# Three row-split attentions inside a four-layer kernel: key and query loads for two groups at a time, masks written in place, fills on another queue, extra units moved behind the values

## The chip, the cores and the metric

One core of one Trainium2 chip runs the whole program in one launch. The metric is device time in microseconds (us), the median over runs of the kernel. A profile is one further execution, recorded instruction by instruction.

## The reference, cut to what matters

Four layers update `x` (8 batches of 512 tokens, 256 channels); each is an attention and a feed-forward part. Layers 0, 1 and 3 hold an attention with 16 heads of 16 channels, the same arithmetic in three kinds:

```
q, k, v = projections of the normalised x (or of the context), 16 heads x 16 channels
scores  = q @ k.T / 4            # per head, 512 x 512; layer 1: causal (j <= i)
out     = softmax(scores) @ v    # max subtracted, then exp, sum, divide
x       = x + gate * (out @ Wo)
```

Layer 0 rotates q and k by position (called a0 here, "self"), layer 1 is causal (a1), layer 3 adds biases (a3). The change touches these three attentions only. The other parts (channel attention, the top-32 attention, four mixtures of experts) are as they were.

## The kernel before, in words

`head_attention` runs two blocks one after the other.

**Projections** (`projecting_heads`, L474). TensorE (PE) projects q and k batch by batch; ScalarE (ACT) and VectorE (DVE) split each fp32 value into three bf16 parts; SyncE (SP) writes the parts to DRAM (L545), 6 transfers of 256 KB a batch, as `(B, 3, P, NC, S)`: the two values of the parity index `c` lie side by side in DRAM. SP's list is in program order: for batch n it starts the load of the next context `a_kvT` (L535, two buffers), waits for q's parts and writes them, waits for k's and writes them, and for n from 1 to 6 then issues the loads of group n - 1. Block a1 ends with SP making two half masks from two whole ones by 8 small transfers (L556). DVE clears `pO` (L1106) at the start of the next block.

**Attention proper** (`attending`, L815). A group is 4 heads of one batch; there are 32 groups, HG = 4 a batch. Each head's scores need products of three-part numbers, done as matmuls over 64 or 35 rows, and two heads sit on the two halves of the rows (`own_rows`), so that their matmuls run side by side. Step s takes the row maxima of group s and the scores, exponentials and values of group s - 2 (LAG = 2). A step has four quarters (`kt`), each with:

- `half_step` twice (pair 0, pair 1): two maximum units (L956), and four score matmuls into `pST` (L977, L983), which ACT turns into exponentials (L1076); DVE reduces each maximum unit (L1117);
- `values` of the quarter before (L1022), into `pO`, which ACT copies out once a group (L1082).

Maxima and extra units share three PSUM banks in turn (`BANKS = 3`, `take`, `bank`): a unit may start when the unit three places earlier in `order` is used up. Extra units (`extras`): "turn" (once a step) turns the maxima of the group before (L970), ACT copies them (L1094), SP writes them to DRAM (L895), waits, and reads them into the rows of `a_qr` that the scores need one step later (L899). "back" x4, "front" x2 and "out" x2 normalise and project a finished batch, in three of every four steps. They stand between the two halves of a quarter. GpSimd (POOL) splits the maxima.

`load_group(n)` issues 18 transfers of 32 or 64 KB (runs of 1 KB) into one of RING = 6 slots. In the attention block SP does for each n: the maxima's write, wait, reads; in a0 and n < 12 one fill (L904: 2.5 to 3 MB from DRAM to DRAM, or 2 MB of x); then, for later = n + 4 from 6 on, a wait for the scores of group n - 2 and `load_group(later)`. All of it is one queue.

Of the kernel before, what the change touches and what calls it, by code (L numbers as in the profile page):

```python
# [6 lines left out]
ALU = mybir.AluOpType  # L7
# [3 lines left out]
BF16 = mybir.dt.bfloat16  # L11
# [400 lines left out]
HALF = P // 2  # L412
KR = 2 * DH
# [21 lines left out]
def head_attention(nc, g, sem, tag, kind, wts, gate):  # L435
    with ExitStack() as ctx:
# [7 lines left out]
        a.s_slot = [sem(f"{tag}_slot{n}") for n in range(RING)]  # L444
        if kind == "causal":
            a.mask_q, a.mask_k = sb(tag + "_mask_q", [P, P], BF16), sb(tag + "_mask_k", [P, P], BF16)
            a.half_q, a.half_k = sb(tag + "_half_q", [P, 2, P], BF16), sb(tag + "_half_k", [P, 2, P], BF16)
# [7 lines left out]
def load_group(sp, a, n):  # L455

    b, hg = divmod(n, HG)
    slot, own, two = n % RING, slice(2 * hg, 2 * hg + 2), 2 * DH  # L460
    for c in range(2):
        at = c * HALF
        q, k = (a.d[name][b].rearrange("r (d l) c t -> c (r d) l t", d=DH)[c][:, own] for name in "qk")
        for tile, row, part in ((a.ql, 0, q[0:two]), (a.ql, two, q[0:two]),
                                (a.kl, 0, k[0:two]), (a.kl, two, k[DH:two]), (a.kl, two + DH, k[0:DH]),
                                (a.qr, 0, q[two:two + DH]), (a.qr, DH, q[0:DH]),
                                (a.kr, 0, k[0:DH]), (a.kr, DH, k[two:two + DH])):
            sp.dma_start(tile[at + row:at + row + part.shape[0], slot], part).then_inc(a.s_slot[slot], 16)


GROUP_LOADS = 16 * 18


def projecting_heads(nc, g, sem, a):  # L474
# [6 lines left out]
             "km", "kr", "qf", "kf", "qa", "qb", "qc", "qd", "ka", "kb", "kc", "kd", "wq0", "wq1", "wk0", "wk1", "kv0", "kv1", "half")  # L481
# [12 lines left out]
    with ExitStack() as ctx:  # L494
# [32 lines left out]
        with nc.Block() as block:  # L527
            @block.sync
            def _(sp):
# [9 lines left out]
                for n in range(B):  # L539
                    if not self_attn and n + 1 < B:  # L540
                        load_ctx(n + 1)
                    for name, parts, ready in (("q", qp, s.qd), ("k", kp, s.kd)):
                        sp.wait_ge(ready, n + 1)
                        for r in range(3):
                            sp.dma_start(a.d[name][n, r], parts[:, n % 2, r]).then_inc(wrote[name][n % 2], 16)  # L545
# [3 lines left out]
                    if 0 < n <= RING:  # L549
                        load_group(sp, a, n - 1)  # L550
                if causal:
                    sp.wait_ge(s.const, 7)
                    for half, mask in ((a.half_q, a.mask_q), (a.half_k, a.mask_k)):
                        for c in range(2):
                            for h in range(2):
                                sp.dma_start(half[c * HALF:(c + 1) * HALF, h], mask[h * HALF:(h + 1) * HALF]).then_inc(s.half, 16)  # L556
                    sp.wait_ge(s.half, 16 * 8)
# [5 lines left out]
            def _(pool):  # L563
# [6 lines left out]
                if causal:  # L570
# [5 lines left out]
                    nc.gpsimd.affine_select(out=a.mask_q[:], in_=a.mask_q[:], compare_op=ALU.is_ge, fill=MASKED, base=0,  # L576
                                            pattern=[[-1, P]], channel_multiplier=1).then_inc(s.const, 1)
                    nc.gpsimd.affine_select(out=a.mask_k[:], in_=a.mask_k[:], compare_op=ALU.is_ge, fill=MASKED, base=0,
                                            pattern=[[1, P]], channel_multiplier=-1).then_inc(s.const, 1)
# [235 lines left out]
def attending(nc, g, sem, a):  # L815
# [15 lines left out]
    def extras(step, kt):  # L831
# [3 lines left out]
        if kt == 1 and 0 <= step - 1 < NG:  # L835
            out.append(("turn", step - 1, 0))
# [13 lines left out]
    for step in range(STEPS):  # L850
        for kt in range(NT):
            if step < NG:
                order += [("max", step, NT * kt + i) for i in range(2)]
# [2216 lines left out]
```

## Time and profile before

| | |
|---|---|
| median of 3 runs | 4140.01 us (4139.48 to 4156.86) |
| the profiled execution's own time | 4149.54 us |
| its span, first to last instruction | 4147.8 us |
| busy: PE, DVE, ACT, POOL | 3386.6, 2273.2, 1499.7, 793.2 us |
| mean granted TensorE clock | 0.89 |
| a0: projections from about 230, attention 343 to 820 | |
| a1: projections 1477 to 1596, attention 1596 to 1990 | |
| a3: projections 3140 to 3260, attention 3260 to 3660 | |

A row of a busy table gives the stretch, then busy us and (in brackets) instructions of PE, PE's weight loads, DVE, ACT and POOL, the granted TensorE clock (1.00 is 2.4 GHz, 0.50 is 1.2 GHz), the busy share of the 16 DMA engines and GB/s. In a timeline, "x2" merges neighbours of one kind, and the bracket behind is the idle time ahead of the instruction and what ended it. "SPq" is SyncE's queue of DMA issues; a `q` time is the issue, not the transfer.

### The profile page before, as it was taken

How to read it: one execution, taken by the hardware profiler on the slowest of the kernel's cores; microseconds unless marked ns; L12 is line 12 of the kernel's file. 1: busy time of each engine (PE TensorE's matmuls, PEld its weight loads, DVE VectorE, ACT ScalarE, POOL GpSimd, SP SyncE). 2: the span in 40 equal slices, each digit the busy share in tenths (PEclk: the TensorE clock that was granted, in tenths of full speed). 3: DMA queues.
4: the chain of work that ended last, by engine and by line, in shares of the span. 5: the costliest groups of instructions: out<-in, count | busy, mean ns of one | idle time of the engine just before them, and what ended most of it. 6: DMA issues, size and time to landing. Idle time of an engine off the chain costs nothing. (4 is left out here: it accounts for less than half of the span.)

```text
span 4147.8 us, 61419 instructions
## 1 busy us (share of the span) xinstructions
PE 3386.6 (82%) x21162; PEld 2157.4 (52%) x21162; DVE 2273.2 (55%) x5445; ACT 1499.7 (36%) x2154; POOL 793.2 (19%) x1080
## 2 busy tenths in 40 slices
PE   6677799979999677888759767859986899957994
PEld 5432223368888544555536534438874333326883
DVE  6667678633224355666431167764336788854334
ACT  0133467612223134555211122213322477732442
POOL 0100000011124200000046400003250000016637
PEclk9887899989999888999679989979998899977997
DMA  3135732132247133222344400013444222214776
GB/s 112 46 109 166 203 114 65 29 116 80 75 165 243 62 127 93 68 65 57 105 104 89 79 18 16 11 56 115 147 127 134 93 65 67 61 70 152 243 208 203
DMA packets 321816, 431.29 MB, mean 104 GB/s; under 512 B 63254, under 2 KB 260182, under 8 KB 319318
## 3 DMA queue, kind: packets, MB, share of 16 engines
q1 hardware_dynamic: 233654, 287.98, 22.9%
q0 software_dynamic: 38912, 92.32, 8.1%
q10 hardware_dynamic: 48960, 47.20, 3.4%
q8 instruction: 173, 2.83, 0.3%
q14 instruction: 117, 0.96, 0.1%
HBM read 269.74 MB, written 186.78 MB: 110 GB/s over the span
## 5 line engine op out<-in xcount | busy, mean ns | idle before, releaser
L1117 DVE TENSOR_REDUCE a_nm<-a_pR 128x1 f32<-128x512 f32 (+3 forms) x1536 | 875.8, 618 | 221.0 <-PE a_pR L956 113.5
L1076 ACT ACTIVATE a_P<-a_pST 128x1024 f32<-128x1024 f32 (+3 forms) x768 | 693.4, 916 | 444.6 <-PE a_pST L983 262.5
L956 PE MATMUL a_pR<-a_kl,a_ql 64*128 64x512 bf16 (+3 forms) x1536 | 554.1, 380 | 39.1 <-DVE a_pO L1106 32.7
L977 PE MATMUL a_pST<-a_ql,a_kl 64*128 64x512 bf16 (+3 forms) x1536 | 432.9, 371 | 84.7 <-DMA a_qr<-a_dm 83.1
L983 PE MATMUL a_pST<-a_qr,a_kr 35*128 35x512 bf16 (+3 forms) x1536 | 428.3, 369 | 0.0
L956 PEld LDWEIGHTS a_pR<-a_kl,a_ql 64*128 64x128 bf16 x1536 | 145.7, 96 | 450.2 <-DVE a_nm L1117 215.5
L1022 PE MATMUL a_pO<-a_P,a_V 128*17 128x512 f32 (+3 forms) x3072 | 371.8, 557 | 1.4 <-ACT a_P L1076 1.3
L920 POOL CAST a_mm<-a_nm 128x16 bf16<-128x16 f32 x96 | 18.8, 196 | 1593.0 <-issue 1073.2
L2656 PE MATMUL m0s_pY<-m0s_W,m0s_hT 128*128 x768 | 179.9, 389 | 0.2 <-issue 0.2
L2115 PE MATMUL m3s_pH<-m3s_W,m3s_xTs 128*128 x704 | 174.5, 391 | 1.4 <-issue 1.4
L977 PEld LDWEIGHTS a_pST<-a_ql,a_kl 64*128 64x128 bf16 x1536 | 106.7, 96 | 124.6 <-DMA a_qr<-a_dm 90.7
L983 PEld LDWEIGHTS a_pST<-a_qr,a_kr 35*128 35x128 bf16 x1536 | 141.3, 97 | 57.5 <-issue 4.8
L2656 PEld LDWEIGHTS m0s_pY<-m0s_W,m0s_hT 128*128 128x128 f32 x768 | 147.0, 196 | 19.8 <-issue 0.5
L1776 DVE TENSOR_SCALAR m1e_y<-m1e_pY,m_gain 128x256 f32<-128x256 f32 x64 | 31.0, 484 | 226.3 <-PE m1e_pY L1738 226.3
L2035 POOL DMA_INDIRECT m3s_yg<-expert_y,m3s_slot x128 | 122.9, 960 | 112.9 <-DMA expert_y<-m3s_ysb 55.3
L2026 POOL DMA_INDIRECT expert_rows<-m3s_xn,m3s_slot x128 | 124.3, 971 | 90.5 <-DVE m3s_slot L1863 52.1
L2115 PEld LDWEIGHTS m3s_pH<-m3s_W,m3s_xTs 128*128 128x128 f32 x704 | 127.8, 195 | 22.0 <-issue 6.9
L2698 ACT ACTIVATE m0s_sg<-m0s_pH 128x256 f32<-128x256 f32 x128 | 48.6, 383 | 220.5 <-PE m0s_pH L2629 220.4
L2629 PE MATMUL m0s_pH<-m0s_W,m0s_xT 128*128 128x256 f32 x512 | 123.3, 402 | 4.3 <-DVE x_all L2795 4.3
L2550 POOL DMA_INDIRECT m0s_yg<-expert_y,m0s_slot x64 | 61.9, 968 | 307.1 <-DMA expert_y<-m0s_ysb 185.4
L2629 PE MATMUL m0s_pH<-m0s_xT,m0s_Wsi 128*128 128x256 f32 x512 | 116.3, 385 | 4.3 <-DVE m0s_hT L2795 4.3
L1738 PE MATMUL m1e_pY<-m_W,m1e_hT 128*128 128x256 f32 x512 | 114.8, 382 | 4.7 <-ACT m1e_hT L1766 4.7
(541 smaller groups left out, 6659.9 us busy)
## 6 DMA issues: line engine op xcount, KB each, us to landing
a_ql<-a_dq SPq DMA_DIRECT2D x384, 64.0 KB, 2.0
m0s_rows<-expert_rows SPq DMA_DIRECT2D x48, 512.0 KB, 4.0
m3s_rows<-expert_rows SPq DMA_DIRECT2D x88, 256.0 KB
expert_y<-m3s_ysb ACTq DMA_DIRECT2D x88, 256.0 KB, 3.9
a_dq<-a_qp SPq DMA_DIRECT2D x72, 256.0 KB, 4.2
a_dk<-a_kp SPq DMA_DIRECT2D x72, 256.0 KB, 2.5
a_kl<-a_dk SPq DMA_DIRECT2D x192, 64.0 KB, 2.0
a_kl<-a_dk SPq DMA_DIRECT2D x384, 32.0 KB, 1.9
```

The costliest lines, as they stand in the source:

```text
L956: last = nc.tensor.matmul(o[:, 0:keys], a.ql[own_rows(j), slot, j // 2, t * P:(t + 1) * P], a.kl[own_rows(j), slot, j // 2, 0:keys], start ...
L977: nc.tensor.matmul(pST[:, pair, j, lo:S], a.kl[own_rows(j), n % RING, pair, kt * P:(kt + 1) * P], a.ql[own_rows(j), n % RING, pair, lo:S], ...
L983: return nc.tensor.matmul(pST[:, pair, j, lo:S], a.kr[own_rows(j, KM), n % RING, pair, kt * P:(kt + 1) * P], a.qr[own_rows(j, KM), n % RIN ...
L1022: last = nc.tensor.matmul(pO[32 * j:32 * j + VW, lo:S], a.V[:, b, kt, 4 * hg + j, :], Pb[:, k % 2, j, lo:S], start=kt == 0, stop=kt == NT - 1)
L1076: nc.scalar.activation(Pb[:, k % 2, 2 * pair:2 * pair + 2, lo:S], pST[:, pair, :, lo:S], ACT.Exp, scale=float(DH) ** -0.5).then_inc(s.exp, 1)
L1117: nc.vector.tensor_reduce(nm[:, step % 2, t, j:j + 1], bank(unit)[:, 0:keys], AX.X, ALU.max, negate=True).then_inc(s.used_dve, 1)
L1738: last = nc.tensor.matmul(pY[:, b % 2, 0:D], hT[:, k % 2, f, b * P:(b + 1) * P], r.W2[:, k % E, f], start=f == 0, stop=f == F - 1)
L2026: nc.gpsimd.indirect_dma_start(used_rows(g.d_rows, p), bass.IndirectOffsetOnAxis(ap=slots.slot[:, j, i:i + 1], axis=0), xn[:, i, :], None) ...
L2035: nc.gpsimd.indirect_dma_start(yg[:, n % GRING], None, used_rows(g.d_y, p), bass.IndirectOffsetOnAxis(ap=slots.slot[:, j, i:i + 1], axis=0 ...
L2115: last = nc.tensor.matmul(pH[:, u % 2, t], xTs[:, n % RX, c, t * P:(t + 1) * P], w1, start=c == 0, stop=c == NC - 1)
L2629: last = nc.tensor.matmul(pH[:, n % 2, k], left, right, start=c == 0, stop=c == NC - 1)
L2656: last = nc.tensor.matmul(pY[:, y % 2, t], hT[:, y % RH, f, t * P:(t + 1) * P], w2, start=f == 0, stop=f == FC - 1)
```

## The change

Five things change in these attentions. (1) The parts are stored in DRAM as `(B, NC, 3, P, S)`, with parts in an order (1, 0, 2) for q and (2, 0, 1) for k, so that two of the loads that took two pieces take one. A write then has runs of 1 KB where it had 2 KB. (2) `load_two_groups(m)` loads groups 2m and 2m + 1 with 14 transfers (runs of 4 KB, the same bytes in all) in place of 2 x 18; in the attention block it is called for every second n, behind the same wait; in the projections for n = 1, 2, 3. PE waits for a pair of slots at even steps. (3) In a1, GpSimd writes each mask in the shape in which it is used (3 x 128 columns, 6 selects instead of 2); the 8 mask transfers and SP's wait go. (4) The fills of a0 are issued by ACT in its third quarter of step n, not by SP. (5) Extra units come behind `values` instead of between the halves of a quarter, "turn" in quarter 0 instead of 1 and the others a quarter earlier at most; ACT does both exponentials of a quarter first, DVE its four reductions first, and the order of the banks follows.

```
-        a.d = {n: nc.dram_tensor(f"{tag}_d{n}", (B, 3, P, NC, S), BF16, kind="Internal").ap() for n in "qk"}
+        a.d = {n: nc.dram_tensor(f"{tag}_d{n}", (B, NC, 3, P, S), BF16, kind="Internal").ap() for n in "qk"}
...
+def load_two_groups(sp, a, m):
+    b, slot, own, two = 2 * m // HG, 2 * m % RING, slice(4 * (m % 2), 4 * (m % 2) + 4), 2 * DH
     for c in range(2):
         at = c * HALF
+        q, k = (a.d[name][b, c].rearrange("r (d l) t -> (r d) l t", d=DH)[:, own] for name in "qk")
         for tile, row, part in ((a.ql, 0, q[0:two]), (a.ql, two, q[0:two]),
+                                (a.kl, 0, k[DH:DH + two]), (a.kl, two, k[two:two + DH]), (a.kl, two + DH, k[DH:two]),
+                                (a.qr, 0, q[DH:DH + two]), (a.kr, 0, k[0:two])):
+            into = tile[at + row:at + row + part.shape[0], slot:slot + 2].rearrange("p n l t -> p (n l) t")
+            sp.dma_start(into, part).then_inc(a.s_slots[m % (RING // 2)], 16)
...
-                    if 0 < n <= RING:
-                        load_group(sp, a, n - 1)
-                if causal:
-                    sp.wait_ge(s.const, 7)
-                    for half, mask in ((a.half_q, a.mask_q), (a.half_k, a.mask_k)):
...
+                    if 0 < n <= RING // 2:
+                        load_two_groups(sp, a, n - 1)
...
-        if kt == 1 and 0 <= step - 1 < NG:
+        if kt == 0 and 0 <= step - 1 < NG:
             out.append(("turn", step - 1, 0))
...
-                    if self_attn and n < g.fills:
-                        sp.dma_start(fills[n][0], fills[n][1]).then_inc(g.s_filled, 16)
                     later = n + RING - LAG
-                    if RING <= later < NG:
+                    if later % 2 == 1 and RING <= later < NG:
...
-                        load_group(sp, a, later)
+                        load_two_groups(sp, a, later // 2)
...
                         half_step(step, n, kt, 0)
+                        half_step(step, n, kt, 1)
+                        if 0 <= k - 1 < NG * NT:
+                            values(k - 1)
                         for what, i, j in extras(step, kt):
...
-                        half_step(step, n, kt, 1)
-                        if 0 <= k - 1 < NG * NT:
-                            values(k - 1)
...
+                        if self_attn and kt == 2 and step < g.fills:
+                            act.dma_start(fills[step][0], fills[step][1]).then_inc(g.s_filled, 16)
                         if 0 <= n < NG:
                             exps(n, kt, 0)
+                            exps(n, kt, 1)
```

## Rows read from the trace of the kernel before

**Rows 1.** Busy us by stage: PE, PEld, DVE, ACT, POOL; clock; DMA; GB/s.

```profile
...
340.00:560.00 220.00, 178.53 (x1098) 51.70 (x1100) 148.71 (x249) 107.60 (x122) 10.84 (x52) 0.83 0.64 193
...
1596.00:1990.00 394.00, 349.50 (x4912) 208.96 (x4912) 257.02 (x583) 204.06 (x325) 26.68 (x128) 0.90 0.22 56
3260.00:3660.00 400.00, 396.62 (x2888) 129.64 (x2888) 344.11 (x583) 282.19 (x324) 26.70 (x128) 0.97 0.21 54
```

**Rows 2.** PE's waits, 330 to 900 us: total, times, longest us.

```profile
...
PE a_pST L977 <- DMA a_qr<-a_dm: 41.0, 12, 8.1
```

**Rows 3.** What PE waited for, 1500 to 2100 us.

```profile
...
PE a_pST L977 <- DMA a_qr<-a_dm: 40.7, 19, 4.9
...
PE a_pK L589 <- DMA a_kvT<-ctx_turned: 19.9, 4, 6.8
```

**Rows 4.** What PE waited for, 3100 to 3750 us.

```profile
...
PE a_pK L589 <- DMA a_kvT<-ctx_turned: 21.2, 4, 7.4
```

**Rows 5.** SyncE queue in order, a1: start, us, line, transfer, count.

```profile
...
1765.39 1.43 SPq L899 DMA_DIRECT2D a_qr<-a_dm  x2
...
1776.27 0.33 SPq L895 DMA_DIRECT2D a_dm<-a_mTb  x1
1777.79 1.44 SPq L899 DMA_DIRECT2D a_qr<-a_dm  x2
```

**Rows 6.** Busy us and granted clock, five us of a1 behind a wait.

```profile
...
1780.00:1785.00 5.00, 3.52 (x29) 2.49 (x31) 1.01 (x3) 1.61 (x2) 0.06 (x1) 0.57 0.27 72
```

**Rows 7.** PE in order of time, a1, one step at full clock.

```profile
...
1796.78 0.39 PE L977 MATMUL a_pST<-a_ql,a_kl 64*128 64x512 bf16 x1
...
1805.29 0.23 PE L956 MATMUL a_pR<-a_kl,a_ql 64*128 64x128 bf16 x1
```

**Rows 8.** ACT in order of time: nine of the 96 copies of turned maxima.

```profile
...
356.92 0.57 ACT L1094 CAST a_mTb<-a_pR 12x512 bf16<-12x512 f32 x1 [19.36 <-PE a_pR L970]
...
572.89 0.56 ACT L1094 CAST a_mTb<-a_pR 12x512 bf16<-12x512 f32 x1
...
1606.31 0.57 ACT L1094 CAST a_mTb<-a_pR 12x512 bf16<-12x512 f32 x1 [19.56 <-PE a_pR L970]
...
1982.95 0.56 ACT L1094 CAST a_mTb<-a_pR 12x512 bf16<-12x512 f32 x1
...
3273.71 0.57 ACT L1094 CAST a_mTb<-a_pR 12x512 bf16<-12x512 f32 x1 [20.80 <-PE a_pR L970]
...
3417.83 0.56 ACT L1094 CAST a_mTb<-a_pR 12x512 bf16<-12x512 f32 x1
...
3468.47 0.56 ACT L1094 CAST a_mTb<-a_pR 12x512 bf16<-12x512 f32 x1
...
3479.04 0.56 ACT L1094 CAST a_mTb<-a_pR 12x512 bf16<-12x512 f32 x1
...
3518.28 0.56 ACT L1094 CAST a_mTb<-a_pR 12x512 bf16<-12x512 f32 x1
```

**Rows 9.** SyncE's DMA issues, a0, beside a fill.

```profile
...
404.47 0.56 SPq L904 DMA_DIRECT2D expert_rows<-in_x  x1
...
413.83 0.33 SPq L895 DMA_DIRECT2D a_dm<-a_mTb  x1
421.04 1.47 SPq L899 DMA_DIRECT2D a_qr<-a_dm  x2
```

**Rows 10.** All engines in order of time, the end of a1's projections.

```profile
...
1591.88 2.51 SPq L556 DMA_DIRECT2D a_half_k<-a_mask_k  x4
1596.19 0.48 DVE L1106 MEMSET a_pO<- 128x512 f32 x1 [8.18 <-PEq L527]
```

**Rows 11.** All engines in order of time, a3, a step without units.

```profile
...
3471.34 7.58 DVE L1117 TENSOR_REDUCE a_nm<-a_pR 128x1 f32<-128x512 f32 x12
...
3475.58 1.94 ACT L1076 ACTIVATE a_P<-a_pST 128x1024 f32<-128x1024 f32 x2 [0.54 <-PE a_pST L983]
```

**Rows 12.** POOL by line, 1400 to 1500 us: count, busy us, mean ns.

```profile
...
L576 POOL TENSOR_SCALAR_AFFINE_SELECT a_mask_q<-a_mask_q 128x128 bf16<-128x128 bf16 x1 | 0.3, 287 | 0.2 <-POOL a_mask_k L573 0.2
```

More of the change, by code:

```diff
@@ L412 @@
 HALF = P // 2
+Q_ORDER, K_ORDER = (1, 0, 2), (2, 0, 1)
 KR = 2 * DH
@@ L541, in _ @@
                         load_ctx(n + 1)
-                    for name, parts, ready in (("q", qp, s.qd), ("k", kp, s.kd)):
+                    for name, parts, ready, order in (("q", qp, s.qd, Q_ORDER), ("k", kp, s.kd, K_ORDER)):
                         sp.wait_ge(ready, n + 1)
-                        for r in range(3):
-                            sp.dma_start(a.d[name][n, r], parts[:, n % 2, r]).then_inc(wrote[name][n % 2], 16)
+                        for m, r in enumerate(order):
+                            sp.dma_start(a.d[name][n, :, m].rearrange("c p t -> p c t"), parts[:, n % 2, r]).then_inc(wrote[name][n % 2], 16)
                     if n in (1, 2):
@@ L852, in attending @@
             if step < NG:
-                order += [("max", step, NT * kt + i) for i in range(2)]
+                order += [("max", step, NT * kt + i) for i in range(4)]
             order += extras(step, kt)
-            if step < NG:
-                order += [("max", step, NT * kt + i) for i in range(2, 4)]
     place = {unit: n for n, unit in enumerate(order)}
@@ L951, in maximum @@
                     j, t = max_unit(i)
-                    if i == 0:
-                        pe.wait_ge(a.s_slot[slot], GROUP_LOADS * (step // RING + 1))
+                    if i == 0 and step % 2 == 0:
+                        pe.wait_ge(a.s_slots[slot // 2], TWO_GROUPS * (step // RING + 1))
                     o = take(("max", step, i))
@@ L963, in mask_maximum @@
                         j, t = max_unit(i)
-                        masked(bank(("max", step, i)), t * P, j, a.half_k).then_inc(s.S, 1)
+                        masked(bank(("max", step, i)), t * P, j, a.mask_k).then_inc(s.S, 1)
                 def turn_maxima(n):
@@ L1003, in half_step @@
                         if causal:
-                            masked(pST[:, pair, 1], kt * P, 1, a.half_q)
+                            masked(pST[:, pair, 1], kt * P, 1, a.mask_q)
                         else:
@@ L1142, in _ @@
                     for kt in range(NT):
-                        for i in range(2):
+                        for i in range(4):
                             maxima(step, NT * kt + i)
@@ L1149, in _ @@
                                 add_output(i, j)
-                        for i in range(2, 4):
-                            maxima(step, NT * kt + i)
                 if self_attn:
```

44 lines of the change are left out of this document (16 added, 28 removed).

## The prediction

> **What bounds the kernel now.** I read the busy time by stage first, since the page's shares average over a dozen stages. In the three attention stages PE is the busiest engine everywhere, but unequally: 0.81 of a0's first 220 us, 0.89 of a1, 0.99 of a3 [rows 1]. The granted clock follows the idle time: 0.83, 0.90, 0.97. a1 does causal work, less than a3, and still takes about as long. Then I read what PE waited for: in a0 41.0 us and in a1 40.7 us for the maxima read back into `a_qr` [rows 2, 3], and in both context attentions some 20 us of the projections for `a_kvT` [rows 3, 4]. Both are transfers at the end of SP's queue.
>
> SP's own queue says why. Its write and reads of the maxima begin at 1776.27 and end at 1779.23, 2.96 us; the 18 loads ahead fill 1766.82 to 1776.27, 9.4 us or 0.52 each [rows 5]. Together 12.4 us a step. The copies of turned maxima show a1's pace: 1982.95 - 1606.31 = 376.6 us over 31 steps, 12.15 each [rows 8]. So a1 runs at SP's issue rate. A step at full clock without a wait takes PE 8.51 us [rows 7].
>
> In a0 SP issues a fill, then 18 loads until 413.83, then the maxima's write, and the reads only at 421.04: the write takes 7.2 us behind the fill in one queue, against 1.5 in a1 [rows 9, 5]. A step is 18 us; 13 steps take 572.89 - 356.92 = 216.0 us where a3 takes 144.1 for the same 13 [rows 8]. a3 is bound by PE with DVE close: four steps take 3518.28 - 3468.47 = 49.8 us, a plain one 10.57, so a batch's extra units add 49.8 - 42.3 = 7.5 us [rows 8].
>
> **The change, part by part.** *Loads.* 14 issues at 0.52 are 7.3 us in two steps; with 2 x 2.96 SP needs 13.2 us in two steps, not 24.8. SP leaves a1's bound. PE's pace there: 31 x 8.51 + 7 batches' units x 7.5 = 316 us, 60 under the 376.6. This is a saving of 60 us, the 40.7 of waits [rows 3] and the rest clock: behind a wait the clock is granted at 0.57 for the next 5 us [rows 6], half speed nearly throughout, and the whole stage has 0.90 [rows 1].
>
> *Order on ACT.* The turned maxima's copy now stands behind both exponentials and ahead of the group's copy (L1082). Two exponentials take 1.94 us and begin (an estimate) 0.9 into the quarter, the copy takes 0.56 [rows 8, 11]: done at 3.4. The third unit behind the turn takes its bank. In a3 PE comes there at 2.5 (a quarter of 10) + 0.4 + 0.75 = 3.65, free. In a1 a quarter is 2.1, so at 3.1, and `values` needs the group's copy as well: 0.3 to 0.6 us a step. I charge 0.5 x 31 = 15 us. a1's attention: 60 - 15 = **45**, bounds 15 (1.5 us a step, if the chain of copy, write, reads sets 10 us) and 60.
>
> That chain in a1: copy done 3.4, write 1.5, two reads 1.4, then PE's restart 2.2 later (1779.23 [rows 5] to about 1781.5, since PE idles 1.48 of the five us from 1780 [rows 6]): 8.5, just inside 8.51. It is what is late next; in three of four steps the extra units cover it.
>
> *Fills.* They leave SP's queue but not the DMA engines, 0.64 busy in this stretch [rows 1]. The write's latency W lies between 1.5 and 7.2 us. Chain: 3.4 + W + 1.5 + 2.2. At 1.5 it is 8.6 and hidden, and all 72 us go; at 7.2 it is 14.3 against a pace of 11.1 (144.1 / 13): 3.2 of wait and about 1.3 of half clock a step, 58 of the 72 stay, 14 saved. Neither bound row is nearer: the engines stay as loaded, but the order is gone. Midway, W = 4.4, gives 11.5: about 1.7 us a step with clock, 22 us. Saving **50**, bounds 14 and 72. ACT's 12 issues of 0.56 [rows 9] lie in an engine 0.71 busy [rows 1]: 2 us lost, bounds 0 and 7.
>
> The trace shows a fill and a maxima write in one queue only. The Trainium skill, DMA: Bandwidth & Descriptors, Queues, rings and completion order, says that each DMA engine takes turns between queues packet by packet; by that W would be near the 1.5 end and the total some 22 us lower. Against it, Trainium Kernel Development and Optimization in the same skill, Key Constraints, says that all queues share the 16 engines and that issuing from several only saves issue time. No run yet shows which.
>
> *Projections.* The waits for `a_kvT` are 19.9 and 21.2 us, nearly all in three waits each (6.6 and 7.1 apiece) [rows 3, 4]. The load stands behind the k writes and the 18 loads, 9.4 us [rows 5]. In the new order 14 loads (7.3) stand there for n = 1 to 3 and none after. The waits fall at every second batch; two shrink by 2.1 and the last goes: 6.6 + 4.2 = 10.8 and 11.3; with one stretch of half clock less each (2 us) **26** together, bounds 10 and 45. a0's projections never wait for context: 0. Writes with 1 KB runs: bounded by 0 and, were each k write to land 0.5 us later, 1.5 us in three tails; covered by 0.46 idle DMA share elsewhere; 0.
>
> *Masks.* Eight issues end at 1594.39 and DVE starts at 1596.19 [rows 10]; two groups of four at 2.5 us are 5.0. Against that the k writes' landing becomes last: **4** saved. Six selects of 0.29 us instead of two [rows 12] are POOL's, in a block of 116 us: 0.
>
> *Place of the extra units in a0 and a3.* DVE needs 7.58 / 12 = 0.63 us for a reduction [rows 11], 10.1 of 10.57 a step, so PE can't gain much from closed-up halves. A split quarter loses a pairing of row halves, at most 0.2 us for each of 96 units and turns of one attention; DVE allows about 0.5 a batch: 8 us; half given back at the shared bank. **+4**, bounds -15 and +20.
>
> Sum: 45 + 50 - 2 + 26 + 4 + 4 = 127 us. The profiled execution took 4149.5 (span 4147.8) and would take 4022; the median of the runs shown lies 9.5 us lower, so 4140 - 127 = **4013 us**.
>
> **The rivals.** *Fills still hold the maxima back.* For it: the DMA share of 0.64, so the fill's bytes are in the way whoever issues them. Against it: the 7.2 us were spent behind a fill in one queue, and a1's same write takes 1.5. a0 saves 14, not 50: 4049. The second of the two rules above would make this the case.
>
> *ACT and the chain bind a1.* The chain's 8.5 is no margin, and the copies stand in a row. a1 saves 18, and the bank costs a0 and a3 0.25 us a step, 16: 4140 - 127 + 27 + 16 = 4056.
>
> *Everything is hidden.* W near 1.5, no wait at the bank, the pairing worth its 0.2: 22 + 15 + 16 more: 3960.
>
> *Slower: the pair of groups comes late.* Both groups of a pair are loaded in step n + 1 for step n + 3. In a1 the reads are issued by 6.3, loads by 13.6, landing some 2 us on: 15.6 of 17.0. Any lateness is one wait at every even step, 13 in each attention. It decides against the change when it passes 127 / 39 = 3.3 us a pair, that is at a landing of 6.7 us where a1 has room for 3.4. The fills could do that in a0, nothing shown could in a1 or a3.
>
> *The loads do not get cheaper*: if an issue costs by its bytes, 14 double ones are 14.6 us, with 5.9 makes 20.5 in two steps, still under 24.8; a1's pace would be 10.4 and lose little. This is no rival of its own; that nothing at all changes needs SP not to be a1's bound, against 12.4 and 12.15.
>
> **How the numbers follow.** Forecast (3985 to 4035) 0.45; fills hold 0.18; everything hidden 0.17; ACT and chain 0.12; within 0.5% (20.7 us, about what a measurement of this kernel can tell from no change) 0.03; slower 0.05. Range 3955 to 4066: it takes in the three other faster cases with the terms' bounds. Faster 0.92, same 0.03, slower 0.05.
>
> **What would show it.** In the profile after: a1's 31 intervals near 332 us, PE's wait for `a_qr` there under 10 us and its clock above 0.96; a0's first 13 steps near 166 us, with W, from L895 to the reads, near 4; one long `a_kvT` wait fewer in a1 and a3; a1's first maximum 4 us after where its k parts' writes land; a3's batch of steps within 0.5 us of 49.8. The prediction is wrong if waits on the slots or on ACT's copies appear in every step, or if W stays at 7.

## The result, and the profile after

The changed kernel takes 4071.52 us (median of 4 runs, 4066.92 to 4081.57) against 4140.68 us for the kernel before on the same chip (4 runs, 4139.48 to 4156.86): a ratio of 0.9828, 95% interval 0.9809 to 0.9847. That is 69 us saved where 127 were forecast, and 5.5 us above the top of the range. The profiled execution took 4081.57 us, the slowest of the four, with a span of 4079.8 against 4147.8.

Read first what each stage takes. In the kernel after, the copies of turned maxima that answer to [rows 8] are these: of a0 the first and the one 13 steps on, of a1 the first and the last, of a3 the first, the one 13 steps on, and the ends of one batch.

```profile
358.56 0.58 ACT L1088 CAST a_mTb<-a_pR 12x512 bf16<-12x512 f32 x1 [18.45 <-PE a_pR L961]
...
565.44 0.57 ACT L1088 CAST a_mTb<-a_pR 12x512 bf16<-12x512 f32 x1
...
1585.69 0.57 ACT L1088 CAST a_mTb<-a_pR 12x512 bf16<-12x512 f32 x1 [15.30 <-PE a_pR L961]
...
1921.30 0.56 ACT L1088 CAST a_mTb<-a_pR 12x512 bf16<-12x512 f32 x1
...
3209.50 0.57 ACT L1088 CAST a_mTb<-a_pR 12x512 bf16<-12x512 f32 x1 [18.57 <-PE a_pR L961]
...
3360.78 0.57 ACT L1088 CAST a_mTb<-a_pR 12x512 bf16<-12x512 f32 x1
...
3400.55 0.57 ACT L1088 CAST a_mTb<-a_pR 12x512 bf16<-12x512 f32 x1
...
3450.54 0.57 ACT L1088 CAST a_mTb<-a_pR 12x512 bf16<-12x512 f32 x1
```

a1's 31 steps take 1921.30 - 1585.69 = 335.6 us, 41.0 less than before and close to the forecast's 332. a3's batch takes 49.99, as before to 0.2. But a0's first 13 steps, 216.0 us before, take 565.44 - 358.56 = 206.9 where 166 was forecast.

Set beside them, a3's 13 steps uncover a slip in the prediction. Here they take 3360.78 - 3209.50 = 151.3 us. The prediction counted 13 from 3273.71 to 3417.83, 144.1 us, and there lie only 12 steps; with the thirteenth, in the kernel before, it is 154.7:

```profile
3428.40 0.56 ACT L1094 CAST a_mTb<-a_pR 12x512 bf16<-12x512 f32 x1
```

The windows answer to [rows 1] and [rows 6], in the same columns: a0's first 220 us, a1, a3, then five us of a0 in which PE waits for the maxima, and the five behind it.

```profile
340.00:560.00 220.00, 175.27 (x1096) 53.29 (x1096) 148.86 (x250) 105.56 (x123) 10.84 (x52) 0.82 0.62 196
...
1570.00:1910.00 340.00, 309.20 (x4678) 185.07 (x4680) 246.27 (x568) 190.13 (x306) 25.88 (x124) 0.96 0.29 67
3190.00:3580.00 390.00, 380.35 (x2790) 128.78 (x2792) 341.36 (x582) 268.14 (x312) 25.84 (x124) 0.96 0.26 59
430.00:435.00 5.00, 3.09 (x25) 0.82 (x21) 3.83 (x7) 2.55 (x3) 0.83 (x4) 1.00 1.09 394
437.00:442.00 5.00, 4.88 (x25) 1.38 (x27) 1.97 (x3) 2.05 (x2) 0.00 (x0) 0.52 0.00 0
```

a1 has its clock back: 0.96 where 0.90 was. a0's first row has not moved: PE is 0.80 busy at a clock of 0.82. The last two rows show why: while PE waits, all 16 DMA engines are full, at 394 GB/s (the share reads above 1 because a packet counts where it starts); once they are empty, PE works, and its clock is granted at 0.52, near the lower of its two levels.

PE's waits, total us, times and longest, answer to [rows 2 to 4]: a0; a1's attention; a1's projections; a3's projections.

```profile
PE a_pST L968 <- DMA a_qr<-a_dm: 35.1, 8, 6.0
...
PE a_pR L947 <- ACT a_mTb L1088: 9.8, 28, 0.5
PE a_pR L947 <- DVE a_On L1117: 6.1, 21, 0.3
PE a_pR L947 <- DVE x_all L1125: 3.0, 12, 0.3
PE a_pST L968 <- DMA a_qr<-a_dm: 1.8, 1, 1.8
...
PE a_pK L584 <- DMA a_kvT<-ctx_turned: 11.5, 2, 5.8
...
PE a_pK L584 <- DMA a_kvT<-ctx_turned: 12.1, 2, 6.2
```

In a1 the 40.7 us for the maxima are gone, and 9.8 + 6.1 + 3.0 = 18.9 us of short waits for a bank stand in their place. The waits for ScalarE's copy come 28 times in 31 steps, which the prediction had named as a sign of being wrong; at 0.35 us each they are within the 0.5 us a step that it had charged. In a0 35.1 of 41.0 us are still there. One long wait for context fewer stands in each of a1 and a3, as forecast. SyncE's queue in a1, to set beside [rows 5], no longer fills the step, though a pair's loads are issued there:

```profile
1744.32 0.30 SPq L888 DMA_DIRECT2D a_dm<-a_mTb  x1
1746.10 1.41 SPq L892 DMA_DIRECT2D a_qr<-a_dm  x2
1747.55 0.87 SPq L467 DMA_DIRECT2D a_ql<-a_dq  x2
...
1754.61 0.42 SPq L467 DMA_DIRECT2D a_kr<-a_dk  x1
1757.66 0.29 SPq L888 DMA_DIRECT2D a_dm<-a_mTb  x1
```

From the first load to the end of the last are 7.5 us (7.3 forecast), and then the queue is idle for 2.6 us until the next maxima are there.

Now a0, the stage that failed. These are SyncE's queue, ScalarE's queue and PE around one fill, the counterpart of [rows 9].

```profile
425.99 0.30 SPq L888 DMA_DIRECT2D a_dm<-a_mTb  x1
427.59 1.47 SPq L892 DMA_DIRECT2D a_qr<-a_dm  x2
...
426.88 0.50 ACTq L1079 DMA_DIRECT2D expert_rows<-in_x  x1
...
437.12 0.61 PE L968 MATMUL a_pST<-a_ql,a_kl 64*128 64x512 bf16 x2 [4.03 <-DMA a_qr<-a_dm]
```

The write takes 427.59 - 425.99 = 1.6 us to its reads: the W of the prediction is short, as the most favourable case had it (7.2 in [rows 9]). It is short because this write is issued 0.9 us ahead of the fill, not because it passes it. The fill is issued between the write and the reads, and the reads, 12 KB in all and issued by 429.06, let PE go only at 437.12. That is 8.1 us where the prediction had taken 2.2 from a1. The wait was not removed; it moved from the write to the reads. When the fill of 426.88 landed says how long it lasts (the row ends with us from issue to landing):

```profile
expert_rows<-in_x ACTq DMA_DIRECT2D x1, 2560.0 KB, 10.0
```

It landed at 436.9, and PE went on at 437.1. In seven of PE's eight long waits for the maxima in a0, the reads were issued beside a fill like this (from 3.4 us after its issue to 0.7 us before it), and PE went on 7.3 to 10.0 us after them; in six of the seven that was within 0.4 us of the landing of that fill, in the seventh 1.9 us before it. So in these steps reads of 12 KB were done only when the fill was, or nearly.

At the start of a1 pO's memset answers to [rows 10], and GpSimd's selects to [rows 12]:

```profile
1576.01 0.48 DVE L1098 MEMSET a_pO<- 128x512 f32 x1 [4.36 <-PEq L526]
...
L569 POOL TENSOR_SCALAR_AFFINE_SELECT a_mask_q<-a_mask_q 128x128 bf16<-128x128 bf16 x3 | 0.9, 289 | 0.2 <-POOL a_mask_k L565 0.2
```

DVE waits 4.36 us instead of 8.18, so 3.8 us less (4 forecast).

The whole difference of the two spans, by stages. "Projections" runs from a_V's memset to pO's, a stage's steps from the first to the last copy of turned maxima.

| stretch | before | after | difference |
|---|---|---|---|
| up to a0's projections | 150.95 | 150.21 | -0.7 |
| projections a0, a1, a3 | 192.0, 155.8, 153.9 | 195.5, 141.1, 142.9 | +3.5, -14.7, -11.0 |
| pO memset to first copy | 14.0, 10.1, 14.0 | 12.8, 9.7, 12.8 | -1.2, -0.4, -1.2 |
| a0, first 13 intervals | 216.0 | 206.9 | -9.1 |
| a0, last 18 | 228.5 | 231.0 | +2.5 |
| a1's 31 | 376.6 | 335.6 | -41.0 |
| a3's 31 | 378.9 | 376.0 | -2.9 |
| a0 to a1's projections | 639.1 | 638.5 | -0.6 |
| a1 to a3's projections | 1122.8 | 1132.5 | +9.7 |
| from a3's last copy | 495.2 | 494.3 | -0.9 |

The differences add up to -68.0, the difference of the spans.

### The profile page after: what moved, and what is told of

It is laid out like the page before. It is cut to its first block and busy times, and to the rows that moved or that the text cites. A ratio compares the mean times of both kernels' runs of the same rounds, so it can differ in the third digit from the quotient of the medians.

```text
span 4079.8 us, 60303 instructions
## 1 busy us (share of the span) xinstructions
PE 3352.8 (82%) x21162; PEld 2151.4 (53%) x21162; DVE 2265.8 (56%) x5445; ACT 1487.9 (36%) x2154; POOL 795.8 (20%) x1084
## 5 line engine op out<-in xcount | busy, mean ns | idle before, releaser
L1109 DVE TENSOR_REDUCE a_nm<-a_pR 128x1 f32<-128x512 f32 (+3 forms) x1536 | 862.2, 617 | 132.8 <-PE a_pR L947 80.3
L1067 ACT ACTIVATE a_P<-a_pST 128x1024 f32<-128x1024 f32 (+3 forms) x768 | 667.2, 911 | 382.3 <-PE a_pST L974 249.2
L947 PE MATMUL a_pR<-a_kl,a_ql 64*128 64x512 bf16 (+3 forms) x1536 | 540.9, 374 | 63.5 <-DVE a_pO L1098 29.4
L974 PE MATMUL a_pST<-a_qr,a_kr 35*128 35x512 bf16 (+3 forms) x1536 | 419.9, 359 | 0.0
```

Of the source, the lines that this page charges most:

```text
L947: last = nc.tensor.matmul(o[:, 0:keys], a.ql[own_rows(j), slot, j // 2, t * P:(t + 1) * P], a.kl[own_rows(j), slot, j // 2, 0:keys], start ...
L974: return nc.tensor.matmul(pST[:, pair, j, lo:S], a.kr[own_rows(j, KM), n % RING, pair, kt * P:(kt + 1) * P], a.qr[own_rows(j, KM), n % RIN ...
L1067: nc.scalar.activation(Pb[:, k % 2, 2 * pair:2 * pair + 2, lo:S], pST[:, pair, :, lo:S], ACT.Exp, scale=float(DH) ** -0.5).then_inc(s.exp, 1)
L1109: nc.vector.tensor_reduce(nm[:, step % 2, t, j:j + 1], bank(unit)[:, 0:keys], AX.X, ALU.max, negate=True).then_inc(s.used_dve, 1)
```

## The experiments

Twelve kernels were run, each in five runs or six. The kernel before ran beside each group of them with medians of 4145.77, 4145.73, 4149.19 and 4151.79 us, so versions are compared by their ratio to it. The intervals of e3, e4, e5, e9 and e11 overlap with the change's: what these five show beside it is read from the stage columns, not from the total. For orientation, the results together; the last four columns are intervals in the profiled execution, as in the table above.

| kernel | median us | ratio to before, 95% | a0, 13 | a0, 18 | a1, 31 | a3, 31 |
|---|---|---|---|---|---|---|
| the change | 4071.52 | 0.9828, 0.9809 to 0.9847 | 206.9 | 231.0 | 335.6 | 376.0 |
| e1, fills early | 4025.30 | 0.9717, 0.9698 to 0.9736 | 155.0 | 230.9 | 335.4 | 375.9 |
| e2, fills in short runs | 4048.84 | 0.9770, 0.9754 to 0.9786 | 181.8 | 231.0 | 335.4 | 376.0 |
| e3, fills on SyncE | 4061.08 | 0.9799, 0.9785 to 0.9813 | 195.5 | 231.0 | 335.8 | 376.0 |
| e4, units between | 4066.13 | 0.9812, 0.9797 to 0.9826 | 222.4 | 226.7 | 319.9 | 375.7 |
| e5, old layout | 4072.64 | 0.9822, 0.9800 to 0.9843 | 207.7 | 231.0 | 335.3 | 376.0 |
| e6, before + fills early | 4091.10 | 0.9875, 0.9853 to 0.9897 | 156.2 | 226.8 | 379.4 | 380.5 |
| e7, e1 + e4 | 4012.62 | 0.9678, 0.9657 to 0.9699 | 154.8 | 226.7 | 321.1 | 375.6 |
| e8, e7 + context first | 3992.66 | 0.9627, 0.9606 to 0.9648 | 154.6 | 226.7 | 322.8 | 376.3 |
| e9, fill after the reads | 4075.18 | 0.9818, 0.9802 to 0.9834 | 201.8 | 230.9 | 335.6 | 376.0 |
| e10, before + loads, masks | 4046.84 | 0.9760, 0.9744 to 0.9775 | 199.9 | 226.7 | 322.4 | 376.0 |
| e11, fills in quarters | 4068.40 | 0.9797, 0.9780 to 0.9813 | 199.1 | 231.0 | 335.4 | 376.0 |
| e12, e8, fills in quarters | 4038.11 | 0.9726, 0.9706 to 0.9745 | 211.2 | 226.7 | 327.9 | 375.7 |

### e1: the fills leave a0's steps

```diff
-                        if self_attn and kt == 2 and step < g.fills:
-                            act.dma_start(fills[step][0], fills[step][1]).then_inc(g.s_filled, 16)
...
+                early = (3, 1, 1, 1, 2, 2, 2, 0)
                 for n in range(B):
                     if self_attn:
+                        for f in range(sum(early[:n]), sum(early[:n + 1])):
+                            act.dma_start(fills[f][0], fills[f][1]).then_inc(g.s_filled, 16)
```

> The changed kernel with the 12 fills issued by ScalarE during a0's projections (3, 1, 1, 1, 2, 2, 2 in batches 0 to 6), none in its attention block. Theory A (in the changed kernel the maxima's reads stand behind a fill although it is on another queue, and that alone makes a0's first 13 steps 207 us): the 13 steps come to a3's 144 to 150, the reads wait nowhere, a0's projections lose at most 5 us, median near 4071 - 55 = 4016. Theory B (the fills' bytes cost DMA time wherever they are put, so they come back as waits in the projections, whose parts and loads share the engines): the steps gain 55 and the projections lose 30 or more, median 4045 or above. Theory C (something else in a0's first steps, the pairs of loads or ScalarE, is slow): the 13 steps stay above 190, median near 4070.

Measured: 4025.30 us. The windows over a0's projections and its first 220 us of attention:

```profile
150.00:340.00 190.00, 125.09 (x352) 62.60 (x352) 119.61 (x184) 50.19 (x54) 10.97 (x3) 0.81 0.81 268
340.00:560.00 220.00, 206.06 (x1452) 67.44 (x1452) 191.51 (x326) 140.90 (x165) 14.23 (x68) 0.92 0.24 60
```

The DMA share has moved from the second row to the first (0.34 and 0.62 in the kernel after). PE is 0.94 busy where it was 0.80, has no wait of 1 us for the maxima left, and the 13 intervals take 155.0 us. The fills cost these steps 51.9 us in the kernel after, and cost a0's projections, where PE does not wait for DMA, 3.6 us (199.1 against 195.5). Theory A of the expectation held; its 144 to 150 us for the steps carry the miscounted interval.

### e6: the same move in the kernel before

> The kernel before with one edit, the fills issued by ScalarE during a0's projections. If the fill ahead of the maxima's write was the whole excess of a0's first 13 steps (216.0 us against a3's 154.7): they come to 155 to 165 and the median to 4141 - 55 = 4086. If SyncE's 18 issues a step (12.4 us with the maxima's transfers) then bind those steps as they bind a1: the 13 steps near 165 or more, median 4090 or above. Nothing changes in a1 (376.6 for 31 intervals) and a3.

Measured: 4091.10 us, ratio 0.9875. The 13 intervals fall from 216.0 to 156.2: the fills cost the kernel before 59.8 us, and that is what there was to win. The change won 9.1 of it. a1 stays at 379.4: nothing of its gain comes from the fills.

### e2: the same bytes in 1 KB runs

```diff
-        fills = [(rows[at:at + size, :], x_rows[0:size, :]) for rows, size in zip(g.d_rows, (3072, 2560, 3072, 3072))
+        fills = [(rows[at:at + size, :].rearrange("(r s) d -> s r d", s=16),
+                  x_rows[0:size, :].rearrange("(r s) d -> s r d", s=16)) for rows, size in zip(g.d_rows, (3072, 2560, 3072, 3072))
```

> The changed kernel, fills where they are, but each of the ten expert fills cut so that its inner run is one row of 1 KB (16 outer pieces), the same bytes. Theory A1 (the DMA engines take turns between the two queues, but in pieces as long as the fill's runs): short pieces let the reads through in about 3 us instead of 8, a0's 13 steps near 160, median near 4025. Theory A2 (an engine finishes what was queued first, or the bytes in flight ahead of the read count whatever their runs): the reads stay at 8 us, the steps near 207, median near 4071; more if short runs make a fill longer.

Measured: 4048.84 us; 13 intervals in 181.8 us, half of what e1 won. PE waits 16.1 us for the maxima instead of 35.1:

```profile
PE a_pST L969 <- DMA a_qr<-a_dm: 16.1, 6, 3.8
```

The DMA queues, 340 to 560 us, of the kernel after and then of e2 (packets, MB, share of 16 engines):

```profile
q10 hardware_dynamic: 992, 33.56, 43.0%
q1 hardware_dynamic: 4767, 9.32, 18.5%
```

```profile
q10 hardware_dynamic: 29120, 33.56, 47.7%
q1 hardware_dynamic: 4491, 10.01, 17.6%
```

q10 is ScalarE's queue with the 12 fills, q1 SyncE's. In packets of 34 KB (33.56 MB / 992) the fills hold the reads longer than in packets of 1.2 KB, though the short ones occupy the engines more. PE goes on 4.7 to 6.6 us after the reads instead of 7.3 to 10.0, and no longer has to wait for the fill's end: at 400.39 it goes on behind the fill of 392.46, which lands at 408.9. So the size of the packets that a small transfer stands behind is part of the cause.

### e3: the fills back on SyncE, behind the reads

```diff
-                        if self_attn and kt == 2 and step < g.fills:
-                            act.dma_start(fills[step][0], fills[step][1]).then_inc(g.s_filled, 16)
...
                 for n in range(NG):
                     max_rows(n)
+                    if self_attn and n < g.fills:
+                        sp.dma_start(fills[n][0], fills[n][1]).then_inc(g.s_filled, 16)
```

> The changed kernel with the fills back on SyncE's queue, behind the maxima's reads of the same group, as before; everything else stays. If the move to ScalarE's queue was worth nothing by itself (theory A2: what counts is what stands ahead of the maxima in the engines): within 10 us of the changed kernel's 4071, and the write of the maxima takes 5 to 8 us in place of the reads. If the separate queue carries a0's gain: 4085 or above, a0's first 13 steps above 220. If the fill behind the reads is better placed than one issued between write and reads: 4040 to 4060, since the reads then go ahead of it and the next write comes a whole step later.

Measured: 4061.08 us; 195.5 us for the 13 intervals, 11.4 fewer than with ScalarE's queue. PE's waits in a0:

```profile
PE a_pR L949 <- DMA a_kr<-a_dk: 17.1, 4, 7.2
...
PE a_pST L970 <- DMA a_qr<-a_dm: 12.0, 5, 2.7
```

The reads are ahead of the fill now, and PE goes on 1.4 us after they are issued; but the next write stands behind it and takes 3.9 to 12.2 us in ten steps, and the pair of groups comes late, four times. That is the prediction's "slower" rival, seen, in a0 and at 17.1 us too small to decide. Another queue was no gain over this place in the same one.

### e9: ScalarE's fill only after the reads have landed

```diff
-                        if self_attn and kt == 2 and step < g.fills:
-                            act.dma_start(fills[step][0], fills[step][1]).then_inc(g.s_filled, 16)
+                        if self_attn and kt == 3 and 1 <= step <= g.fills:
+                            act.wait_ge(mr[(step - 1) % 2], 32 * ((step - 1) // 2) + 32)
+                            act.dma_start(fills[step - 1][0], fills[step - 1][1]).then_inc(g.s_filled, 16)
```

> The changed kernel with each fill issued by ScalarE one quarter later and only once the maxima's reads of that step have landed; the bytes, the runs and the queue are as before. If what counts is which of fill and reads enters the DMA engines first (theory): the reads land in about 2 us, and the next write, some 7 us behind the fill's issue, waits 3 to 6 us; a0's 13 steps 165 to 185, median 4030 to 4050. If the separate queue never helps and all bytes must pass (rival): the stall moves whole to the next write, the 13 steps stay near 200 and the median near 4065.

Measured: 4075.18 us, no gain; 13 intervals in 201.8 us. My expectation missed, the rival's held. ScalarE in order of time, the landing of its fill of 452.61, SyncE's queue, and PE's wait for the exponentials in a0:

```profile
452.61 0.50 ACTq L1080 DMA_DIRECT2D expert_rows<-in_x  x1
453.49 1.94 ACT L1067 ACTIVATE a_P<-a_pST 128x1024 f32<-128x1024 f32 x2 [5.89 <-DMA a_qr<-a_dm]
...
expert_rows<-in_x ACTq DMA_DIRECT2D x1, 12.6
...
460.37 0.30 SPq L888 DMA_DIRECT2D a_dm<-a_mTb  x1
465.41 1.41 SPq L892 DMA_DIRECT2D a_qr<-a_dm  x2
...
PE a_pST L968 <- ACT a_P L1067: 22.9, 8, 4.3
```

Free of the fill, the reads of 449.81 are done 1.4 us after they are issued. But the fill of 452.61 is still under way when the next write comes 7.8 us later, and that write takes 5.0 us: the fill lands at 465.2, the write is done at 465.4. The edit has a cost of its own too: ScalarE stands still until the reads have landed, 5.89 us here, and its exponentials with it, so that PE waits 22.9 us for `a_P`. How the 201.8 us divide between the two is not shown. Keeping the reads free of the fill is not enough: a fill lands 10 us and more after its issue, a step without stalls is 11.9 us (154.7 / 13), and so the next write meets it.

### e11 and e12: the fills in quarters

```diff
-        fills = [(rows[at:at + size, :], x_rows[0:size, :]) for rows, size in zip(g.d_rows, (3072, 2560, 3072, 3072))
+        fills = [(rows[at:at + size, :], x_rows[0:size, :]) for rows, size in zip(g.d_rows, (768, 640, 768, 768))
...
-                        if self_attn and kt == 2 and step < g.fills:
-                            act.dma_start(fills[step][0], fills[step][1]).then_inc(g.s_filled, 16)
+                        if self_attn and 4 * step + kt < g.fills:
+                            act.dma_start(fills[4 * step + kt][0], fills[4 * step + kt][1]).then_inc(g.s_filled, 16)
```

The copies of x are cut the same way, 48 issues in all. e12 is e8 (below) with its fills placed like this.

> The kernel after, with each of the 12 fills cut into four quarters of a quarter of the bytes; ScalarE issues one quarter in each quarter of a step, 48 issues in all. Same bytes in the same 12 steps. Theory (a maxima write or read that meets a fill in flight lands only when about all of that fill's bytes are through: 2.6 to 3.1 MB at some 380 GB/s, 7 to 10 us): each meeting now costs at most 2.5 us, which the 11 us step of a0 can mostly hide. a0's first 13 intervals fall from 206.9 to between 155 and 175, PE's waits for the maxima there from 35.1 us to under 10, the time to between 4020 and 4045. Rival (the bytes of the fills themselves are the price, since the engines are 0.62 busy with them, or a small transfer loses a fixed time to any fill in flight, however long): the 13 intervals stay above 195, and the time between 4060 and 4085, more if the 36 further issues on ScalarE cost 0.5 us each on the path.

> The fastest version so far (loads in pairs, extra units between the halves, context loaded ahead of the pair of groups), but with the fills in quarters in a0's steps instead of whole in a0's projections. It leaves a0's projections alone (195 us instead of 200). Theory: a0's first 13 intervals between 155 and 175, and the time between 3985 and 4010. Rival (the bytes are the price): 13 intervals above 200, the time above 4030.

Measured: 4068.40 and 4038.11 us, 13 intervals in 199.1 and 211.2 us. Both expectations missed, and both fell where their rivals had put them: four pieces of a quarter are no cheaper than one fill. (e2 shows that this does not hold for every way of cutting.) e11's queues, and each quarter's issues, KB and median us to landing:

```profile
q10 hardware_dynamic: 2432, 33.56, 44.9%
q1 hardware_dynamic: 4440, 9.00, 14.8%
...
expert_rows<-in_x ACTq DMA_DIRECT2D x24, 768.0 KB, 6.5
expert_rows<-in_x ACTq DMA_DIRECT2D x16, 640.0 KB, 5.4
```

A quarter lands after 5.4 to 6.5 us, while ScalarE issues the next one of a step 1.6 to 2.5 us later (412.07, 413.68, 416.07, 418.54). They pile up and are much like one fill again. (e12's profiled execution was the slowest of its five, 12 us over the median.) This makes an arithmetic plain that the prediction lacks. In the kernel after the fills occupy 43.0% of 220 us, 94.6 us; SyncE's transfers 18.5%, 40.7. Together 135.3 us of all 16 engines in 12 to 13 steps which, unhindered, last 155. The engines would have to be 0.87 busy while each step passes a write and then its reads through them. That is tight, but it isn't a limit by itself: e2 asks for more (65.3% of 220 us, 143.7) and takes 25.1 us less.

### e4: the extra units back between the row halves

```diff
                         half_step(step, n, kt, 0)
-                        half_step(step, n, kt, 1)
-                        if 0 <= k - 1 < NG * NT:
-                            values(k - 1)
                         for what, i, j in extras(step, kt):
...
+                        half_step(step, n, kt, 1)
+                        if 0 <= k - 1 < NG * NT:
+                            values(k - 1)
```

The order of banks, the turn's quarter, the maxima on DVE and the exponentials on ScalarE go back with it.

> The changed kernel with the extra units back between the halves of a quarter and the turn in quarter 1, orders of banks, ScalarE and VectorE with them. The theory of the prediction (ScalarE's order costs a1 0.5 us a step, 15 us, and a3 and a0 gain 2 us each from the closed-up halves): median 8 to 12 us lower, 4061, a1's 31 intervals near 323, a3's batch of four steps 49.8 against 50.0. Rival (the later turn leaves the chain of write and reads 2 us less, so a1 waits for its maxima again): a1's intervals at 345 or more, median 4080 or above. Second rival (the place is worth nothing): within 5 us of 4071.

Measured: 4066.13 us, which the intervals do not tell from the change. a1 takes 319.9 us, 15.7 fewer than after the change, and the late half of a0 4.3 fewer. PE's waits in a1, 1590 to 1920 us:

```profile
PE a_pST L970 <- DMA a_qr<-a_dm: 3.0, 5, 1.6
PE a_pR L949 <- DMA a_kr<-a_dk: 1.5, 1, 1.5
PE a_pR L949 <- DVE a_nm L1112: 1.0, 4, 0.4
PE a_pST L970 <- ACT a_P L1069: 0.3, 1, 0.3
```

None of the 18.9 us of bank waits is left. a0's 13 intervals take 15.5 us more in this order, and that eats the gain: the write comes later and is then behind the fill (it takes 6.3 to 12.2 us in six steps in a row). Where the fills are away (e7 against e1) the same edit is worth 12.7 us whole.

### e5: the old layout in DRAM

```diff
-        q, k = (a.d[name][b, c].rearrange("r (d l) t -> (r d) l t", d=DH)[:, own] for name in "qk")
+        q, k = (a.d[name][b].rearrange("r (d l) c t -> c (r d) l t", d=DH)[c][:, own] for name in "qk")
```

The arrays in DRAM and the part writes go back to [B, 3, P, NC, S] with it; loads stay in pairs.

> The changed kernel with the old layout in DRAM (parity inside), still two groups in 14 transfers: loads in runs of 1 KB, writes of parts in runs of 2 KB. The prediction gave the layout nothing. If that holds: within 5 us of the changed kernel's 4071, and the projections of a1 and a3 as in it (141 and 143 us). If 4 KB runs are what shortened SyncE's queue (rival), an issue of L467 takes longer with short runs and a1's 31 intervals rise above 345. If short write runs cost the projections, those get 2 to 4 us shorter each.

Measured: 4072.64 us, ratio 0.9822 beside 0.9828; projections and attentions are within 1 us of those after the change. The layout makes no difference that can be measured here.

### e10: loads in pairs, layout and masks alone

This is e3 and e4 together: the kernel before, with SyncE issuing the fills and the units between, but the loads in pairs, the layout and the masks of the change.

> The kernel before with the layout, the loads of two groups and the masks alone (fills on SyncE's queue and units between the halves, as before). If these three carry the change: a1's 31 intervals at 320 and the stage times of the projections as in the changed kernel (141 and 143 us), a0's 13 steps under the 216.0 of before by SyncE's shorter list, near 200, and the median at 4055 to 4065, below the changed kernel's 4071: then moving the fills and the units cost time. If the fills' move or the units' place carries a part: 4080 or above.

Measured: 4046.84 us, ratio 0.9760 (0.9744 to 0.9775) against 0.9828 (0.9809 to 0.9847). The two parts left out, the fills on ScalarE's queue and the units behind the values, made the change worse by 0.7%, some 28 us. That is more than e3 (0.3%) and e4 (0.2%) give back alone: with the fills in SyncE's queue the late turn costs a0's steps 4.4 us (199.9 against 195.5), with ScalarE's it costs them 15.5.

### e7 and e8: the best version

e7 joins e1 and e4. e8 also lets SyncE load context n + 2 ahead of the pair of groups:

```diff
                 if not self_attn:
                     load_ctx(0)
+                    load_ctx(1)
                 for n in range(B):
-                    if not self_attn and n + 1 < B:
-                        load_ctx(n + 1)
...
+                    if not self_attn and n + 2 < B:
+                        load_ctx(n + 2)
```

> The changed kernel with the fills in a0's projections and the extra units back between the halves. The two edits gave -46 and -5 us alone; the second lost 15.5 us in a0's first 13 steps, where the fills are, and gained 15.7 in a1. If that loss was the fills' (theory): it goes when they go, and the sum is -46 - 5 - 15 = -66, median near 4005. If it belongs to the late turn itself: -51, median near 4020, and a0's 13 steps stay 10 us above e1's 155.0.

> As e7_both, and SyncE starts the context of batch n + 2 ahead of the pair of groups instead of behind it. Theory (two waits of 6 us each in a1's and in a3's projections are for a_kvT behind 14 issues; the load is 2 + 4 us long and needed 9 us later): both waits go, 12 us in each plus a stretch of half clock, and the median is 20 to 30 us under e7's. Rival (the load is late because the k parts before it are late, not for the 14 issues): waits of 3 us or more stay and the gain is under 10 us.

Measured: 4012.62 and 3992.66 us. e7 lies halfway between its two theories (4005 and 4020); its 154.8 us in a0's steps say that the 15.5 us lost in e4 were the fills'. e8's waits shrink but do not go, and its gain is at the low end of what was expected. PE's wait for context in a1's projections, e7 and then e8:

```profile
PE a_pK L584 <- DMA a_kvT<-ctx_turned: 12.0, 2, 6.0
```

```profile
PE a_pK L585 <- DMA a_kvT<-ctx_turned: 4.2, 2, 2.8
```

The projections fall from 141.6 to 131.4 us in a1 and from 140.8 to 131.3 in a3: 7.8 us of a1's 10.2 are wait; the other 2.4 are not traced. e8 is the fastest version, 3.7% under the kernel before. Against e6, e7 shows what the pairs of loads (with the layout and the masks) are worth where neither fills nor bank are in their way: a1's steps take 321.1 us instead of 379.4.

## Why the prediction was wrong

**The step that failed is the term for the fills**: "Saving 50, bounds 14 and 72". With ScalarE's issues it was 48; it measured 9.1, under the 14 at which the term was bounded, and that is 39 of the 58 us by which the sum was too high. Two steps of the working failed, and two slips worked against them.

*The wrong transfer was bounded.* The chain was "3.4 + W + 1.5 + 2.2", with only W left open. W did fall, to 1.6 us. But a fill can stand before the reads as well as before the write, and 2.2, taken from a1 where there are no fills, was put in as fixed. It measured 8.1 in the rows above, and 7.3 to 10.0 in the seven waits behind a fill: what is left of the fill, to within 0.4 us in six of them. Shown by the trace of the change, by e9, where the write is done 0.2 us after the fill that it meets, and by e2 and e3, in which the wait for the maxima falls with shorter packets or with another order.

*The DMA share was read off a stretch that was itself stretched.* [rows 1] shows 0.64 of 220 us, 141 us of work for 12 fills and what else is loaded. The prediction noted "the engines stay as loaded" and stopped. Set against the 155 us which those steps last without a stall, the same 141 us are 0.91. That left little room for another order, and nine versions with the fills in the steps in packets of 14 KB and more (before, the change, e3, e4, e5, e9, e10, e11, e12) gave 195 to 222 us. Only taking the bytes away (e1, e6, e7, e8: 155 to 156 us) removed the whole cost. The share is not the whole cause, though: e2, with the same bytes in the same place and the engines fuller, came to 181.8.

*Two slips made the term smaller, not larger.* An interval was miscounted: a0's excess was 216.0 - 154.7 = 61.3 us, not 72, and the pace to hide behind was 11.9 us, not 11.1. And the 2.2 us is one wait of 19; in the other 18 of a1 PE went on 1.3 to 1.5 us after the reads. With both put right the prediction's chain at W = 4.4 is 3.4 + 4.4 + 1.5 + 1.4 = 10.7 us, wholly hidden, and the term becomes 61: the method would have missed by 11 us more. That the forecast was no further off is luck.

The prediction set two rules side by side. The Trainium skill, DMA: Bandwidth & Descriptors, Queues, rings and completion order, has each engine take turns between queues by whole packets. e2, with packets of 1.2 KB instead of 34, fits it in that the waits shrink; the 8.1 us do not follow from it. An estimate: 34 KB at a sixteenth of the 394 GB/s above are 1.4 us a packet, so a read that waited one turn would be through long before the fill, and it was done with it. Why is not settled. The Trainium skill's other rule, in Trainium Kernel Development and Optimization, Key Constraints, is that issuing from several engines only saves issue time. The times fit it: e3, with the fills in SyncE's queue, is not slower than the change, 0.9799 against 0.9828. The rival "fills still hold the maxima back" was the right one in its cause; its 4049 gave a0 a saving of 14 us (9.1 measured), and the rest of the 22.5 us by which it was low are mostly the terms below.

**The other terms**, forecast and measured:

- *a1's attention*, 45 and 41.0. The parts were right: e7 against e6 gives 58.3 for the loads (60 in the prediction), and e4 gives 15.7 back for ScalarE's order and the shared bank (15). The rival in which ScalarE and the chain bind a1, so that it saves only 18, did not come about; what did was the charge of 15 us inside the forecast. It need not be paid: in e4 a1 saves 56.7. The chain was no limit: the step without units takes 8.77 us, 0.26 over [rows 7], and PE waits once, 1.8 us, for the maxima.
- *Projections and masks*, 30 and 25.7 (14.7 + 11.0). The masks' part is the 3.8 us by which DVE waits less; the long waits went from three to two in each stage.
- *Place of the units in a0 and a3*, +4 and +0.4 (2.9 in a3, -2.5 in a0's late steps). DVE's 10 us a step, which the prediction named as the limit, left no more: a plain step of a3 now takes 10.22 us, and its 16 reductions 10.03.
- *Not forecast*: 9.7 us more between a1's last copy and a3's projections. In the seven versions with units behind the values this stretch takes 1128.7 to 1135.5 us, in the seven with units between 1121.5 to 1132.6. Some 3 us of that are the turned copy coming a quarter earlier in its step (an estimate: 335.6 / 31 is 10.8 us a step); the rest was not settled. a0's projections, where code and loads hardly differ, vary by several us from one profile to another (192.0 to 195.5 in the versions with the fills in the steps), so the +3.5 there says nothing. With the fills in them they take 196.2 to 202.3 (e1, e6, e7, e8).

What stays open: by what mechanism a read in one queue is done only with the fill in the other, and how the 52 us that fills cost in a0 divide between full engines and long packets. e2 takes half away with shorter packets at the same bytes, e11 with packets of 14 KB (33.56 MB / 2432) only 8 us; since e11's pieces also pile up, and e12's 13 intervals are longer than e11's, the order in which small transfers happen to meet them is of the same size, some 10 to 20 us.

## What to carry to other kernels

Turn a DMA share into microseconds of work, and divide it by the time that the stretch will last once the stall is gone, before counting on a better order of transfers. Here it came to 0.9, and moving the bytes to another stage was worth 52 to 60 us, shorter packets 25, and another queue or place with the same long packets at most 11 more than the change. When a big transfer moves to another queue, follow every small transfer of the chain, write and reads, past it; a latency taken from a stage without the big one is not a bound; here it was what was left of the big one. And take a change of several parts apart: two of the parts here cost 0.7% and were hidden behind the gain of the others.

## What the runs showed of the hardware

- Reads of 12 KB on SyncE's queue took 8.1 us when a DRAM to DRAM transfer of 2.6 MB to 3.1 MB had been issued 0.7 us earlier on ScalarE's, and 1.3 to 1.5 in 18 of 19 waits of a1, where there is none. In six of seven such waits of a0 PE went on within 0.4 us of the landing of the large transfer, 10.0 to 12.3 us after its issue. Two queues did not keep them apart.
- Packet size decides part of it: the same 33.56 MB in 29120 packets instead of 992 took 47.7% instead of 43.0% of the engines in the same window, and PE's wait for the small reads fell from 35.1 to 16.1 us.
- A load with twice the bytes cost SyncE's queue no more to issue: 7.5 us for 14 in a1, 0.53 each, against 0.52 before.
- Behind a fill issues themselves took long: two loads issued 5 us after one (of 409.59) occupied SyncE's queue for 4.74 us where two take 0.87 in a1.

```profile
414.75 4.74 SPq L467 DMA_DIRECT2D a_ql<-a_dq  x2
```
